# Two value passes in place of three for the 65-key tile of a cross-attention kernel

## The chip, the cores and the metric

The kernel runs on one core of one Trainium2 chip. The metric is the device time of a run in microseconds (us), the median over runs; less is better. A profiled execution of the same program gives the trace in which the rows below were read. Its engines are PE (TensorE's matmuls), PEld (TensorE's weight loads), DVE (VectorE), ACT (ScalarE), POOL (GpSimd) and SP (SyncE); the line numbers (L919) are those of the kernel's file.

## The reference

One layer: cross-attention of 256 latents over a context of 1601 tokens and the latents themselves, and then a mixture of experts. Cut to what matters here:

```python
# x: (4, 256, 512), ctx: (4, 1601, 512); 16 heads in 4 key/value groups, head size 96
hidden = concat([ctx, layernorm(x)], axis=1)          # 1857 keys
q = layernorm(x) @ Wq.T; k = hidden @ Wk.T; v = hidden @ Wv.T
attn = softmax(q @ k.T / sqrt(96), axis=-1)           # 4 heads of queries share a group's keys
x = x + (attn @ v) @ Wo.T
x = x + mean over the top 2 of 8 of relu(layernorm(x) @ W_e + b_e)
```

## The kernel before

Everything is float32. A product is made exact enough by splitting each operand into a high part that TensorE's reduced format (fp32r) holds and a low rest: `hi x hi + hi x lo + lo x hi`, three matmuls for each product (`three_passes`, `split_product`). ScalarE rounds (a Copy into the fp32r buffer), and VectorE or GpSimd subtracts to get the low part.

The kernel has three blocks with a barrier between them: norm and queries, attention, and output with experts. Attention runs over 4 batches. For each batch there is a projection stage (`project`): the hidden rows come in 5 chunks of up to 384 columns, keys are made for each chunk in 3 blocks, values in tiles of 128 keys; 30 items in all, and the last (the value tile with 65 keys) comes behind the first scores of the batch. The context of the next batch is rounded into the same buffer `work` (`split_h`: ScalarE L684, VectorE L764) that holds the exponentials, as soon as the last tiles' values have been read.

Then comes `attend`: 4 key/value groups x 15 key tiles, the first 14 of 128 keys and the last of 65 (1857 = 14 x 128 + 65). Step g of the 60 is one tile of one group, against 1024 queries (4 heads x 256) in two halves of 512 columns. TensorE's order at step g is: six score matmuls of tile g (L909 to L911), then six value matmuls of tile g - 2 (L919, in `values`), three for each half. In steps 3 to 12 of a group it also does jobs for the next group's maximum (L885), which VectorE reduces (L770). The values add up over a group's 15 tiles in the banks `o_ps`.

ScalarE turns the scores of tile g into exponentials twice (`exps`): L723 gives the high part into `work`, L724 the full value in place in the scores' banks; VectorE subtracts the two (`split_p`, L790), which gives the low part and frees the banks for the scores of tile g + 2. At g = 0 and g = 59 of a batch all this goes by halves.

At a turn to a new group ScalarE copies one half of the finished output out of `o_ps` (L733, in `attend`, in front of the exponentials of the new group's third tile) and VectorE the other (L802); the new group's first values wait for both (`o_copied`). Behind the exponentials of a group's first tile ScalarE also rounds the queries of the next group (L668, in groups 1 and 2 of 0 to 3), and GpSimd subtracts (L558). GpSimd's queue holds besides this the loads of context and queries and the product with the inverse sums (`norm`). In the last batch's last group ScalarE and VectorE also round pieces of the output weights (L744, L859), one behind each tile's exponentials.

Each engine works its own instruction list in the order written; engines wait for each other by semaphores only. The value projection's result is rounded by ScalarE (L708) and subtracted by VectorE (L815). Its 97th column per group is ones, set once by GpSimd's memsets, so that the values' product also gives the softmax sums.

## Time and profile before

| what | us |
|---|---|
| median of 3 runs (lowest, highest) | 1319.61 (1319.01, 1320.16) |
| the profiled execution's own time | 1318.83 |
| its span, first to last instruction | 1317.0 |
| TensorE busy in the span | 1272.4 |
| VectorE busy | 900.4 |
| ScalarE busy | 703.3 |
| GpSimd busy | 189.7 |

The profiled execution is 0.78 us below the median, and its span 1.8 us shorter than its own time. TensorE's matmuls overlap (one starts while the one before still drains), so its busy time says only that it has hardly a gap; its pace is read from the starts of its instructions. Of the span, attention takes from about 84 to 1131 us.

### The profile page before, as it was taken

What the parts mean: (1) busy time and instruction counts of PE and PEld (TensorE: products, weight loads), DVE (VectorE), ACT (ScalarE), POOL (GpSimd) and SP (SyncE); (2) the same over time, 40 slices, a digit from 0 to 9 for tenths busy, and PEclk for the clock granted to TensorE, in tenths of its full rate; (3) what the DMA queues carried; (4) which work ended last, traced back from release to release, by engine and by line L of the source; (5) the groups of instructions that cost most, each with busy time, mean ns of one, the idle gap of its engine ahead of it and who ended that gap; (6) DMA issues with size and microseconds to landing.
All of it is one profiled execution on the core that took longest, in us unless ns stands there. A gap on an engine that the chain in (4) does not pass through costs nothing. (4 is left out here: it accounts for less than half of the span.)

```text
span 1317.0 us, 15934 instructions
## 1 busy us (share of the span) xinstructions
PE 1272.4 (97%) x5936; PEld 1026.2 (78%) x5936; DVE 900.4 (68%) x1371; ACT 703.3 (53%) x885; POOL 189.7 (14%) x182
## 2 busy tenths in 40 slices
PE   7999999999999999999999999999999999999994
PEld 5889877777898777778987777789877777787773
DVE  7217787684577877845778768457788776776645
ACT  4334556657544566576445665763456658631431
POOL 4230001001110010011100100120001000022353
PEclk9999999999999999999999999999999999999897
DMA  6730001121430021214300200221101004865588
GB/s 219 250 117 20 13 1 52 51 90 46 169 107 13 1 68 35 90 48 175 99 13 1 85 10 25 75 82 32 61 1 37 1 25 122 270 222 194 182 299 281
DMA packets 72668, 121.25 MB, mean 92 GB/s; under 512 B 10479, under 2 KB 33007, under 8 KB 72592
## 3 DMA queue, kind: packets, MB, share of 16 engines
q1 hardware_dynamic: 60432, 83.65, 20.0%
q0 software_dynamic: 9008, 30.56, 6.9%
q10 hardware_dynamic: 3152, 6.03, 1.3%
q8 instruction: 48, 0.79, 0.2%
q14 instruction: 28, 0.23, 0.1%
HBM read 92.62 MB, written 48.49 MB: 107 GB/s over the span
## 5 line engine op out<-in xcount | busy, mean ns | idle before, releaser
L790 DVE TENSOR_TENSOR work<-banks,work 128x1024 fp32r<-128x1024 f32 (+3 forms) x248 | 294.7, 1188 | 170.9 <-ACT banks L724 162.0
L723 ACT ACTIVATE work<-banks 128x1024 fp32r<-128x1024 f32 (+3 forms) x248 | 247.2, 997 | 271.3 <-PE banks L911 271.3
L770 DVE TENSOR_REDUCE a_m_part<-banks 128x1 f32<-128x512 f32 (+1 forms) x512 | 311.5, 635 | 45.3 <-PE banks L885 41.0
L919 PE MATMUL banks<-work,values_hi 128*97 128x512 f32 (+1 forms) x960 | 302.0, 396 | 0.0
L724 ACT ACTIVATE banks<-banks 128x1024 f32<-128x1024 f32 (+3 forms) x248 | 245.9, 992 | 0.0
L885 PE MATMUL banks<-a_kt_hi,a_q_hi 96*128 96x512 f32 (+1 forms) x512 | 193.0, 384 | 4.2 <-DVE a_m_part L770 4.2
L919 PEld LDWEIGHTS banks<-work,values_hi 128*97 128x97 f32 (+1 forms) x960 | 154.3, 163 | 53.7 <-ACT group_result L733 2.2
L909 PE MATMUL banks<-a_q_hi,a_kt_hi 97*128 97x512 f32 (+1 forms) x480 | 190.5, 397 | 2.4 <-DVE work L790 2.4
L910 PE MATMUL banks<-a_q_lo,a_kt_hi 96*128 96x512 f32 (+1 forms) x480 | 190.3, 396 | 0.0
L911 PE MATMUL banks<-a_q_hi,a_kt_lo 96*128 96x512 f32 (+1 forms) x480 | 189.1, 394 | 0.0
L919 PE MATMUL banks<-work,values_lo 128*97 128x512 f32 (+1 forms) x480 | 188.9, 394 | 0.0
L30 PE MATMUL banks<-wv_hi,work 128*128 128x384 f32 (+1 forms) x480 | 138.5, 337 | 0.0
L885 PEld LDWEIGHTS banks<-a_kt_hi,a_q_hi 96*128 96x128 f32 x512 | 96.0, 188 | 35.8 <-DVE a_m_part L770 17.0
L30 PE MATMUL banks<-work,wk_hi 128*128 128x384 f32 (+1 forms) x480 | 120.8, 330 | 1.6 <-DVEq L756 1.6
L558 POOL TENSOR_TENSOR a_q_lo<-queries_landing,a_q_hi 96x1024 fp32r<-96x1024 f32 x16 | 40.2, 2514 | 562.9 <-ACT a_q_hi L668 562.8
L909 PEld LDWEIGHTS banks<-a_q_hi,a_kt_hi 97*128 97x128 f32 (+1 forms) x480 | 88.4, 184 | 31.4 <-issue 4.1
L911 PEld LDWEIGHTS banks<-a_q_hi,a_kt_lo 96*128 96x128 f32 (+1 forms) x480 | 89.6, 187 | 22.7
L910 PEld LDWEIGHTS banks<-a_q_lo,a_kt_hi 96*128 96x128 f32 (+1 forms) x480 | 89.7, 187 | 21.5
L919 PEld LDWEIGHTS banks<-work,values_lo 128*97 128x97 f32 (+1 forms) x480 | 77.8, 162 | 33.5
L30 PEld LDWEIGHTS banks<-work,wk_hi 128*128 128x128 f32 x480 | 86.6, 188 | 4.2 <-DVEq L756 2.0
L705 ACT ACTIVATE a_kt_hi<-banks 96x384 fp32r<-96x384 f32 (+1 forms) x120 | 57.1, 476 | 61.1 <-PE banks L30 59.1
L30 PEld LDWEIGHTS banks<-wv_hi,work 128*128 128x128 f32 (+1 forms) x480 | 86.7, 185 | 1.3
(191 smaller groups left out, 1469.7 us busy)
## 6 DMA issues: line engine op xcount, KB each, us to landing
slot_rows<-empty_slots SPq DMA_DIRECT2D x8, 2112.0 KB, 12.5
landing<-context_t POOLq DMA_DIRECT2D x14, 768.0 KB, 7.9
queries_t<-queries_leaving SPq DMA_DIRECT2D x24, 256.0 KB, 3.9
queries_landing<-queries_t POOLq DMA_DIRECT2D x16, 384.0 KB, 3.8
sums_spread<-softmax_sums SPq DMA_DIRECT2D x16, 384.0 KB, 3.2
attended_t<-group_result SPq DMA_DIRECT2D x16, 384.0 KB, 3.4
values_lo<-attended_t SPq DMA_DIRECT2D x8, 768.0 KB, 5.6
e_xg<-slot_rows SPq DMA_DIRECT2D x21, 264.0 KB, 3.9
```

The lines of the kernel that those rows point to most:

```text
L30: last = nc.tensor.matmul(out, stationary, moving, start=(n == 0), stop=(n == len(pairs) - 1))
L558: nc.gpsimd.tensor_tensor(q_lo[:, kv % 2, :], q_raw[:].rearrange("d g q -> d (g q)"), q_hi[0:HD, kv % 2, :], ALU.subtract).then_inc(q_spli ...
L705: nc.scalar.activation(kt_hi[dst, kv, s0:s0 + w], pr_ps[n % NB][src, 0:w], ACT.Copy).then_inc(pr_hi_done, 1)
L723: nc.scalar.activation(p_at(0, g)[0:m, cols], s_in[:, cols], ACT.Exp, scale=SCALE)
L724: nc.scalar.activation(s_in[:, cols], s_in[:, cols], ACT.Exp, scale=SCALE).then_inc(exp_done if whole else exp_half_done, 1)
L770: nc.vector.reduce_max(m_part[:, j, c:c + 1], m_ps[:, n % 2, 0:JOB_CHUNKS[c][1]], AX_X).then_inc(mm_reduced, 1)
L790: nc.vector.tensor_tensor(p_at(1, g)[0:m, cols], full[:, cols], p_at(0, g)[0:m, cols], ALU.subtract).then_inc(p_split if whole else p_half ...
L885: nc.tensor.matmul(m_ps[:, n % 2, 0:w], q_hi[0:HD, kv % 2, j * P:(j + 1) * P], kt_hi[0:HD, kv, s0:s0 + w], start=True, stop=True).then_inc ...
L909: nc.tensor.matmul(out, kt_hi[0:R, kv, keys], q_hi[0:R, kv % 2, cols], start=True, stop=False)
L910: nc.tensor.matmul(out, kt_hi[0:HD, kv, keys], q_lo[0:HD, kv % 2, cols], start=False, stop=False)
L911: return nc.tensor.matmul(out, kt_lo[0:HD, kv, keys], q_hi[0:HD, kv % 2, cols], start=False, stop=True)
L919: last = nc.tensor.matmul(o_ps[0:R, half, :], stationary, moving, start=(t == 0 and n == 0), stop=(t == NTL - 1 and n == 2))
```

## The change

For the 65-key tile, 65 rows of the 128 that TensorE sums over are in use. The change puts a part of the third pass into the empty rows. In the exponentials' buffers of this tile, rows 96 to 127 take copies of high exponentials: GpSimd copies keys 0 to 31 within the high buffer (`stack_hi`), ScalarE keys 32 to 63 from the high into the low buffer (behind `exps`). Both copies read SBUF. In the value buffers the same rows take the high values of the matching keys, written by ScalarE out of the projection's bank. The single key left over (index 64) is doubled: the hidden chunk of odd width gets one more column that repeats its last, so scores, exponentials and values have 66 rows, and row 65 carries the second product of that key. Rows 66 to 95 of the values are zero. Then two matmuls per half do what three did: high values x low buffer, low values x high buffer.

What it adds: 1 ScalarE and 1 GpSimd copy of 32 x 1024 for each group (two of 32 x 512 each at the last group of a batch), three more ScalarE instructions at the last value tile of a projection, one narrow column on ScalarE and on VectorE for each batch, six memsets once, and TensorE's waits for `hi_stacked` and `lo_stacked`. It also drops a memset of a one-element table with its wait (the exponential's table is loaded from a constant's first element), and in the output stage one semaphore takes the place of two (`std_done`, `id_done`) with the same order of waits. The scores of the last tile and its projection use 66 columns in place of 65.

```diff
...
+    QUARTER, ODD, UPPER = P // 4, P // 2, 3 * P // 4
+    TWICE = ODD + 1
...
+        def stacked(b, g, whole):
+
+            return b * (KV + 1) + g // NTL + (2 if g == NG - 1 and whole else 1)
...
+            def stack_hi(b, kv):
+                g = (kv + 1) * NTL - 1
+                for cols, whole in column_parts(g):
+                    if whole:
+                        pool.wait_ge(exp_done, b * NG + g + 1)
+                    else:
+                        pool.wait_ge(exp_half_done, halves(b, g))
+                    nc.gpsimd.tensor_copy(p_at(0, g)[UPPER:P, cols], p_at(0, g)[0:QUARTER, cols]).then_inc(hi_stacked, 1)
...
                     load_h(b, 1)
+                    stack_hi(before, KV - 1)
                     split_q(b, 0)
                     load_q(b, 1)
...
+                    nc.gpsimd.memset(v_hi[ODD:UPPER, NTL - 1, :, :].bitcast(F32), 0.0).then_inc(ones_set, 1)
...
+                    nc.gpsimd.memset(v_lo[UPPER:P, NTL - 1, :, HD:R].bitcast(F32), 1.0).then_inc(ones_set, 1)
+                    pool.wait_ge(ones_set, 9)
...
+                    if kv < KV - 1:
+                        stack_hi(b, kv)
 
             batch(0, None)
             for b in range(B - 1):
                 batch(b + 1, b)
+            stack_hi(B - 1, KV - 1)
...
+                    if w % 2:
+                        nc.scalar.activation(h_at(0, c)[:, part, w:w + 1], h_raw[:, c % 2, part, w - 1:w], ACT.Copy)
...
+                    elif is_last(i):
+                        v_ps = pr_ps[n % NB][:, 0:KVD].rearrange("p (k d) -> p k d", k=KV)
+                        act.wait_ge(ones_set, 9)
+                        nc.scalar.activation(v_lo[ODD:TWICE + 1, i, :, 0:HD], v_ps[ODD:TWICE + 1], ACT.Copy)
+                        nc.scalar.activation(v_lo[UPPER:P, i, :, 0:HD], v_ps[0:QUARTER], ACT.Copy)
+                        nc.scalar.activation(v_hi[UPPER:P, i, :, 0:HD], v_ps[QUARTER:ODD], ACT.Copy)
+                        nc.scalar.activation(v_hi[0:TWICE, i, :, 0:HD], v_ps[0:TWICE], ACT.Copy).then_inc(pr_hi_done, 2)
...
-                m = TILES[g % NTL][1]
+                t = g % NTL
+                m = TWICE + 1 if is_last(t) else P
...
+                    if is_last(t):
+                        if whole:
+                            act.wait_ge(exp_done, b * NG + g + 1)
+                        else:
+                            act.wait_ge(exp_half_done, halves(b, g))
+                        nc.scalar.activation(p_at(1, g)[UPPER:P, cols], p_at(0, g)[QUARTER:ODD, cols], ACT.Copy).then_inc(lo_stacked, 1)
...
-            def values(g, half):
+            def values(b, g, half):
                 kv, t = divmod(g, NTL)
-                m = TILES[t][1]
                 cols = slice(half * BANK, (half + 1) * BANK)
-                pairs = three_passes(v_hi[0:m, t, kv, :], v_lo[0:m, t, kv, :], p_at(0, g)[0:m, cols], p_at(1, g)[0:m, cols])
+                if is_last(t):
+                    whole = half == 1 or len(column_parts(g)) == 1
+                    pe.wait_ge(hi_stacked, stacked(b, g, whole))
+                    pe.wait_ge(lo_stacked, stacked(b, g, whole))
+                    pairs = ((v_hi[:, t, kv, :], p_at(1, g)[:, cols]), (v_lo[:, t, kv, :], p_at(0, g)[:, cols]))
+                else:
+                    pairs = three_passes(v_hi[:, t, kv, :], v_lo[:, t, kv, :], p_at(0, g)[:, cols], p_at(1, g)[:, cols])
                 for n, (stationary, moving) in enumerate(pairs):
                     last = nc.tensor.matmul(o_ps[0:R, half, :], stationary, moving,
-                                            start=(t == 0 and n == 0), stop=(t == NTL - 1 and n == 2))
+                                            start=(t == 0 and n == 0), stop=(is_last(t) and n == 1))
...
```

## Rows read from the trace of the kernel before

**Rows 1.** The page: busy us of TensorE, share of the span, instructions.
```profile
PE 1272.4 (97%) x5936; PEld 1026.2 (78%) x5936; DVE 900.4 (68%) x1371; ACT 703.3 (53%) x885; POOL 189.7 (14%) x182
```

**Rows 2.** TensorE at the first turn: start us, us, engine, line, operation.
```profile
206.14 0.62 PE L919 MATMUL banks<-work,values_hi 65*97 65x512 f32 x2
...
207.53 0.40 PE L909 MATMUL banks<-a_q_hi,a_kt_hi 97*128 97x512 f32 x1
...
208.94 0.63 PE L919 MATMUL banks<-work,values_hi 128*97 128x512 f32 x2
```

**Rows 3.** ScalarE at the same turn.
```profile
201.67 1.01 ACT L724 ACTIVATE banks<-banks 65x1024 f32<-65x1024 f32 x1
203.54 1.03 ACT L723 ACTIVATE work<-banks 128x1024 fp32r<-128x1024 f32 x1 [0.86 <-PE banks L911]
...
205.40 1.04 ACT L668 ACTIVATE a_q_hi<-queries_landing 96x1024 fp32r<-96x1024 f32 x1
...
208.20 0.59 ACT L733 ACTIVATE group_result<-banks 97x512 f32<-97x512 f32 x1
```

**Rows 4.** Who waited for whom, weight loads, 85 to 1131: us, times, longest.
```profile
PEld banks L919 <- ACT group_result L733: 2.2, 12, 0.2
```

**Rows 5.** Weight loads at the same turn.
```profile
208.84 0.26 PEld L919 LDWEIGHTS banks<-work,values_hi 128*97 128x97 f32 x2 [0.18 <-ACT group_result L733]
...
212.99 0.19 PEld L885 LDWEIGHTS banks<-a_kt_hi,a_q_hi 96*128 96x128 f32 x1 [0.43 <-DVE a_m_part L770]
```

**Rows 6.** ScalarE at the end of the first batch.
```profile
342.68 0.59 ACT L724 ACTIVATE banks<-banks 65x512 f32<-65x512 f32 x1
343.19 1.63 ACT L684 ACTIVATE work<-landing 128x768 fp32r<-128x768 f32 x2
```

**Rows 7.** VectorE there.
```profile
344.06 1.83 DVE L764 TENSOR_TENSOR work<-landing,work 128x768 fp32r<-128x768 f32 x2
346.94 1.76 DVE L764 TENSOR_TENSOR work<-landing,work 128x1536 fp32r<-128x1536 f32 x1 [1.06 <-ACT work L684]
```

**Rows 8.** Weight loads there.
```profile
345.07 0.30 PEld L30 LDWEIGHTS banks<-work,wk_hi 128*128 128x128 f32 x2 [0.21 <-DVE work L764]
```

**Rows 9.** ScalarE at the first batch's first scores.
```profile
156.50 0.49 ACT L708 ACTIVATE values_hi<-banks 65x384 fp32r<-65x384 f32 x1
157.83 1.02 ACT L723 ACTIVATE work<-banks 128x1024 fp32r<-128x1024 f32 x1 [0.84 <-PE banks L911]
```

**Rows 10.** VectorE there, at the turn, and beside GpSimd's product.
```profile
159.81 1.23 DVE L790 TENSOR_TENSOR work<-banks,work 128x1024 fp32r<-128x1024 f32 x1 [2.16 <-ACT banks L724]
...
208.34 1.21 DVE L790 TENSOR_TENSOR work<-banks,work 128x1024 fp32r<-128x1024 f32 x1
...
365.36 2.65 DVE L764 TENSOR_TENSOR work<-landing,work 128x1536 fp32r<-128x1536 f32 x1
```

**Rows 11.** TensorE at the first batch's fourth score tile.
```profile
161.18 0.48 PE L909 MATMUL banks<-a_q_hi,a_kt_hi 97*128 97x512 f32 x1 [0.60 <-DVE work L790]
```

**Rows 12.** Groups by line and shape: busy us, mean ns, idle before.
```profile
L705 ACT ACTIVATE a_kt_hi<-banks 32x384 fp32r<-32x384 f32 x48 | 23.3, 486 | 1.2
```

**Rows 13.** All engines at the end of attention.
```profile
1128.49 0.62 ACT L744 ACTIVATE values_hi<-values_lo 128x512 fp32r<-128x512 f32 x1
...
1129.20 0.68 DVE L859 TENSOR_TENSOR values_lo<-values_lo,values_hi 128x512 fp32r<-128x512 f32 x1
...
1130.22 0.40 PE L919 MATMUL banks<-work,values_lo 65*97 65x512 f32 x1
...
1131.33 0.47 PE L1818 MATMUL banks<-wk_hi,values_hi 128*128 128x512 f32 x1 [0.71 <-PEq L397]
```

**Rows 14.** Groups by line and shape, GpSimd's query split and a memset.
```profile
L558 POOL TENSOR_TENSOR a_q_lo<-queries_landing,a_q_hi 96x1024 fp32r<-96x1024 f32 x16 | 40.2, 2514 | 562.9 <-ACT a_q_hi L668 562.8
...
L583 POOL MEMSET a_kt_hi<- 1x7432 f32 x1 | 6.3, 6306 | 0.1
```

**Rows 15.** GpSimd in the second batch's projection.
```profile
364.01 2.39 POOL L563 TENSOR_TENSOR group_result<-group_result,sums_spread 96x1024 f32<-96x1024 f32 x1 [10.54 <-DMA sums_spread<-softmax_sums]
```

More of the change, by code:

```diff
@@ L368, in attention @@
     CREDIT = 3
+    QUARTER, ODD, UPPER = P // 4, P // 2, 3 * P // 4
+    TWICE = ODD + 1
+    assert TILES[-1][1] == ODD + 1 and SE == S + 1 and CHUNKS[-1][1] % P == ODD + 1
     assert NPR % 6 == 0 and NG % PSLOTS == 0 and KVD == CW and GQ == 2 * BANK and NJB % 2 == 0
@@ L445, in attention @@
         exp_half_done = sem("a_exp_half_done")
+        hi_stacked = sem("a_hi_stacked")
+        lo_stacked = sem("a_lo_stacked")
         p_split = sem("a_p_split")
@@ L533, in even, with is_last @@
             return w + w % 2
+        def is_last(t):
+            return t == NTL - 1
+        def stacked(b, g, whole):
+            return b * (KV + 1) + g // NTL + (2 if g == NG - 1 and whole else 1)
         H_PARTS_AHEAD = sum(len(h_parts(c)) for c in range(H_AHEAD))
@@ L691, in project @@
                 if before is None:
-                    act.wait_ge(table_set, 1)
-                    nc.scalar.activation(table[:], table[:], ACT.Exp)
+                    nc.scalar.activation(table[:], ident[0:1, 0:1], ACT.Exp)
                 for what, n, c, i, _jobs in projections():
@@ L756, in _ @@
             dve.sem_inc(h_split, CREDIT + H_PARTS_AHEAD)
-            nc.vector.memset(table[:], 0.0).then_inc(table_set, 1)
             dve.sem_inc(mm_reduced, CREDIT)
             def split_h(b, c):
-                w = even(CHUNKS[c][1])
+                w = CHUNKS[c][1]
                 for n, part in enumerate(h_parts(c)):
                     dve.wait_ge(h_hi_done, b * (NCH + 1) + (1 + n if c == 0 else c + 2))
+                    if w % 2:
+                        nc.vector.tensor_tensor(h_at(1, c)[:, part, w:w + 1], h_raw[:, c % 2, part, w - 1:w], h_at(0, c)[:, part, w - 1:w],
+                                                ALU.subtract)
                     nc.vector.tensor_tensor(h_at(1, c)[:, part, 0:w], h_raw[:, c % 2, part, 0:w], h_at(0, c)[:, part, 0:w],
@@ L905, in scores @@
                 s0, m = TILES[t]
+                m = even(m)
                 keys = slice(s0, s0 + m)
@@ L961, in project @@
                     else:
-                        m = TILES[i][1]
+                        m = even(TILES[i][1])
                         at = i % (CW // P) * P
@@ L1001, in attend @@
                             pe.wait_ge(o_copied, CREDIT + (b * KV + kv) * 2)
-                        values(g - 2, 0)
+                        values(b, g - 2, 0)
                         if g > NG:
@@ L1008, in attend @@
                             job(b, *later)
-                        values(g - 2, 1).then_inc(pv_done, 1)
+                        values(b, g - 2, 1).then_inc(pv_done, 1)
             project(0)
@@ L1793, in count @@
                 if n == 0:
-                    pe.wait_ge(id_done, 1)
+                    pe.wait_ge(std_and_id_done, 2)
                 if n >= 2:
```

24 lines of the change are left out of this document (16 added, 8 removed).

## The prediction

> **What bounds the kernel now.** I read four views. First the page: TensorE is busy 1272.4 of the 1317.0 us span [rows 1], so a stage with no TensorE gap is bound by it. Then TensorE's instructions in order of time around the turn from one key/value group to the next, where the 65-key tile lies. The six value matmuls of this tile start at 206.14 and the next line's first at 207.53 [rows 2]: 1.39 / 6 = 0.232 us each, the same pace as with 128 rows. So a matmul left out is worth 0.232 us if TensorE does not wait right behind it. The last two views are the list of waits and the other engines' timelines, to see what it would wait for. The tile comes 16 times (4 groups x 4 batches), at three kinds of places: 12 turns inside a batch, 3 ends of a batch followed by the next projection, and the end of attention.
>
> **At a turn.** The first values of the new group (208.94) may start only when both halves of the old output are copied out (o_copied). ScalarE copies one half, at 208.20 for 0.59 us, so until 208.79 [rows 2, 3]. The weight loads of L919 wait for that copy at all 12 turns, 2.2 us in total [rows 4]; here the first starts at 208.84, 0.05 after the copy's end [rows 5]. TensorE itself shows no gap there because its queue of streaming matmuls just covers the wait: the copy is on the edge. It cannot come earlier with fewer value matmuls, since ScalarE's sequence is set from before them: it starts at 203.54 when the scores of the new group's first tile are done, and goes exponentials, query rounding (205.40), exponentials, copy without a gap [rows 3].
>
> **Term 1: the saved passes.** 16 x 2 = 32 matmuls x 0.232 = 7.4 us. At the 12 turns two fewer matmuls (0.465 us) lie before the scores of tile 2, whose values wait for o_copied; what is saved is waited for. I take 0 there. At the turn without a query rounding (the last of each batch) ScalarE's second exponentials start on their scores, which precede the saved matmuls, so the copy is not earlier there either.
>
> **Term 2: ScalarE's copy at a turn.** It is 32 rows x 1024. The nearest rows say that rows do not matter (65 and 128 rows both near 1.02) and that a copy from SBUF takes 1.04, while such instructions follow each other every 0.93 (two from 203.54 to 205.40) [rows 3]. It waits for the end of the exponentials before it (201.67 + 1.01 = 202.68), so it starts near 202.72 and frees ScalarE at 203.66 to 203.76, against 203.54 now: 0.12 to 0.22 late. With a query rounding in the sequence (2 turns x 4 batches) this goes through to o_copied and to TensorE. Against it: TensorE's scores of tile 2 are done 0.465 earlier, so VectorE's split of that tile ends earlier, and that may shorten a job's wait for VectorE soon after (0.43 us at 212.99, most of it covered by streaming) [rows 5]; I count 0.1 of it. I take +0.05 x 8 = 0.4; ends -0.8 and +1.8. At the other four turns ScalarE idles before the second exponentials: 0.
>
> **Term 3: the ends of a batch.** Here ScalarE works on halves: four exponentials without a gap, the last at 342.68, and straight on to the rounding of the next batch's context, 343.19 [rows 6]. VectorE subtracts from 344.06 [rows 7], and the projection's first weight load waits for that to 345.07, with 0.21 us idle [rows 8]; TensorE itself has no gap. This is a second place exactly on the edge. The change puts two copies of 512 columns into this ScalarE sequence, each behind a wait for its own preceding instruction. The pace of 512-column instructions is 0.50 (342.68 to 343.19). The wait ends the overlap of 0.1 that neighbours have (0.59 long at a pace of 0.50 [rows 6]) and adds a few hundredths, as at 208.84: 0.62 to 0.75 each. So the rounding is 1.24 to 1.5 us late, and the subtraction and the projection with it. The two saved matmuls lie in front of this wait and bring nothing. VectorE, SP's output queue and GpSimd's loads for the new batch are behind, but all move with it. I take 1.3 x 3 = 3.9; ends 3.7 and 4.5.
>
> **Term 4: the value projection's last tile.** One ScalarE instruction (L708, 156.50, 0.49) becomes four of 384 columns per partition. They lie before the exponentials of the batch's second tile, which start at 157.83 after 0.84 us of idleness [rows 9]. VectorE splits these from 159.81 [rows 10], and TensorE waits for it, standing still 0.60 us before 161.18 [rows 11]; this is a true gap, in all 4 batches. Three more instructions cost 3 x 0.41 = 1.24 if they overlap, or 3 x 0.51 = 1.53 if they follow as the key pieces do (486 ns and 1.2 / 48 = 0.025 idle) [rows 12]. L708's successor can start at 156.91 to 157.01, so the delay is 156.95 + 1.24 - 157.83 = 0.36, or up to 0.67 with the slower pace; nothing behind it absorbs it. I take 0.5 x 4 = 2.0; ends 1.0 and 2.7.
>
> On this the Trainium skill speaks (ScalarE: Activation LUTs, What ACT_TABLE_LOAD costs): back-to-back ACTIVATEs overlap by about 93 ns. By that rule this term is an estimate of 0.36 x 4 = 1.4 us; the row of the key pieces shows no overlap, and would give 2.7. I go between because the new copies, like the second key piece, read partitions other than those they write.
>
> **Term 5: the end of attention.** ScalarE's last piece starts at 1128.49, VectorE's at 1129.20 for 0.68, and after the block's end TensorE goes on at 1131.33, 0.71 after its own last matmul of 1130.22 [rows 13]. With two copies the piece starts 1.2 later, VectorE ends near 1131.0 in place of 1129.88, which is past TensorE's 1130.62. +0.45; ends 0.2 and 0.8.
>
> **Term 6: GpSimd.** A one-input copy is not in the trace. Its bounds are the two-input operation (2514 ns for 1024 columns) and the memset (6306 ns for 7432, 0.85 ns each, so near 1.0 us) [rows 14]. I take 1.5, half that for 512 columns. At a turn it starts at 202.7 and the values of the tile start at 206.14: 3.4 us of cover, enough at both ends. At the end of a batch its second half starts near 343.9 and is done by 344.6 to 345.2, while the projection waits for ScalarE until 346.3: hidden by term 3. In its queue it stands behind loads that are issued long before and in front of the query split, which waits for ScalarE anyway. The six memsets and their waits run once, near 87 us, far ahead of the first scores: 0.
>
> The contention of the two engines has a row: VectorE's subtraction of two SBUF inputs took 2.65 us at 365.36 beside GpSimd's product of 364.01 to 366.40, and 1.76 without [rows 7, 10, 15]. The exponentials' split has one input in PSUM and took 1.21 us at 208.34 [rows 10], which ran beside GpSimd's query split. The Trainium skill has it as an exclusive lock of the shared port pair (SBUF — State Buffer, on the engine ports): an operation with two SBUF inputs waits for the whole GpSimd instruction. By that rule an estimate of 0 for us, as the half copies end just before the context's subtraction; if they ran 1 us longer it would be up to 1 us x 3.
>
> **Term 7: small edits.** The extra column of the odd chunk is one short instruction on ScalarE and one on VectorE (a job waits for VectorE there, with TensorE just covered): +0.3; ends 0 and 0.8. 66 columns in place of 65 change no pace. The table's memset and wait are gone and the two semaphores of the output stage are merged with the same order: 0.
>
> **The sum.** 0.4 + 3.9 + 2.0 + 0.45 + 0.3 = 7.05 us on the profiled execution's 1318.83 us (span 1317.0), so 1325.9; the median of the runs is 0.8 higher, 1326.6. All low ends give +4.1, all high ones +10.6: 1323.7 to 1330.2.
>
> **Rivals.**
> A. *The output copy does not hold the turns.* The L919 waits are only 0.18 each and TensorE shows no gap, so perhaps the order of two events and no limit. Then 12 x 0.465 = 5.6 is kept: +1.5, 1321.1. Against it: the copy's end and the release are 0.05 apart twelve times.
> B. *TensorE is the bound at all 16 places,* so that also the context's rounding is no limit: all 7.4 kept and terms 2, 3 and 5 gone, -7.4 + 2.3 = -5.1, 1314.5. It holds if ScalarE's rounding may start 1.3 later and the projection still follows on the last matmul. For it: TensorE is 97% busy [rows 1] and shows no gap at any of these places. Against it: the weight load already waited 0.21 [rows 8].
> C. *GpSimd's copy is slow,* since it moves data across partitions, twice the two-input price: 4.8 us against 3.4 of cover costs 1.4 x 12 = 17 more, and about 1 x 3 at the ends: 7 + 20 = 27, near 1347. It decides from 3.4 us on. Against it: nothing in the trace shows such a cost, nor excludes it.
>
> **Chances.** Forecast 0.76, A 0.10, B 0.07, C 0.07. Two tenths of a per cent, about what can be told from no change, are 2.6 us. A is within it; B is faster; the forecast and C are slower, less a little of the forecast's low edge. Faster 0.08, same 0.11, slower 0.81. The range reaches from A's time to just past the sum's high end, 1321 to 1331.
>
> **What would show it.** In the profile after: at a turn TensorE with a gap of about 0.5 us before the new group's first values, released by L733's successor; at a batch's start a gap of about 1.1 in place of 0.60 before the scores of the fourth tile; at a batch's end a TensorE gap of over a microsecond before the projection, released by VectorE's subtraction of the context; GpSimd's copies between 1.0 and 2.4 us. The prediction is wrong if the projection starts earlier than now relative to the last scores, if the turns have no gap, or if values of the 65-key tile wait for hi_stacked.

## The result and the profile after

The changed kernel takes 1331.33 us (median of 4 runs, 1329.62 to 1332.8), the kernel before 1319.31 beside it (4 runs, 1317.89 to 1320.16): a ratio of 1.0083 [1.0064, 1.0102]. It is slower by 0.8%; the prediction was 1326.6, with 1321 to 1331 as its range, so the median lies 0.3 us above the upper end. The profiled execution took 1332.8 us, with a span of 1331.0.

The page, busy time of the engines after:

```profile
PE 1270.2 (95%) x5904; PEld 1019.6 (77%) x5904; DVE 901.0 (68%) x1374; ACT 727.3 (55%) x921; POOL 208.6 (16%) x208
```

Against [rows 1] TensorE has the 32 matmuls less, but only 2.2 us less busy time in a span that is 14.0 us longer, so the loss is idle time. ScalarE has 24.0 us more work, GpSimd 18.9.

Where the idle time lies is in the list of waits, weight loads and matmuls from 85 to 1145 (us, times, longest):

```profile
PEld banks L979 <- ACT group_result L785: 9.7, 12, 0.9
...
PEld banks L30 <- DVE work L818: 4.7, 3, 1.6
...
PE banks L979 <- ACT group_result L785: 3.9, 8, 0.5
PE banks L964 <- DVE work L844: 3.5, 4, 0.9
...
PE banks L30 <- DVE work L818: 3.3, 3, 1.1
```

The wait of [rows 4] has grown from 2.2 to 9.7 us, and at 8 of the 12 turns TensorE itself now stands still, 0.5 each: these are the turns with a query rounding (at the other four it is 0.13). The two other new gaps are those of a batch's fourth score tile (0.9, [rows 11] had 0.60) and of the next projection (1.1, none before).

The first turn after, ScalarE, then TensorE, its weight load and GpSimd (start us, us, engine, line, operation, idle before):

```profile
203.75 1.01 ACT L770 ACTIVATE banks<-banks 66x1024 f32<-66x1024 f32 x1
204.79 1.06 ACT L777 ACTIVATE work<-work 32x1024 fp32r<-32x1024 f32 x1
205.87 1.03 ACT L769 ACTIVATE work<-banks 128x1024 fp32r<-128x1024 f32 x1
206.79 1.02 ACT L770 ACTIVATE banks<-banks 128x1024 f32<-128x1024 f32 x1
207.84 1.06 ACT L705 ACTIVATE a_q_hi<-queries_landing 96x1024 fp32r<-96x1024 f32 x1
...
210.65 0.58 ACT L785 ACTIVATE group_result<-banks 97x512 f32<-97x512 f32 x1
...
211.29 0.69 PE L979 MATMUL banks<-work,values_hi 128*97 128x512 f32 x2 [0.49 <-ACT group_result L785]
...
211.28 0.25 PEld L979 LDWEIGHTS banks<-work,values_hi 128*97 128x97 f32 x2 [0.92 <-ACT group_result L785]
...
204.82 1.03 POOL L579 CAST work<-work 32x1024 fp32r<-32x1024 f32 x1 [47.38 <-ACT banks L770]
```

Read it against [rows 3, 5]. From the 65-key tile's second exponentials to the next ones it was 201.67 to 203.54 = 1.87; it is 203.75 to 205.87 = 2.12, 0.25 more. From them to the weight load it was 7.17 (to 208.84); it is 7.53, 0.36 more. The other 0.11 is at the query rounding: 1.05 behind the exponentials before it, where it was 0.94. GpSimd's copy is done at 205.85, long before its values.

The end of the first batch after, ScalarE, VectorE, TensorE:

```profile
343.49 0.59 ACT L769 ACTIVATE work<-banks 66x512 fp32r<-66x512 f32 x1 [0.84 <-PE banks L966]
343.99 0.58 ACT L770 ACTIVATE banks<-banks 66x512 f32<-66x512 f32 x1
344.60 0.63 ACT L777 ACTIVATE work<-work 32x512 fp32r<-32x512 f32 x1
345.26 0.59 ACT L769 ACTIVATE work<-banks 66x512 fp32r<-66x512 f32 x1
345.75 0.58 ACT L770 ACTIVATE banks<-banks 66x512 f32<-66x512 f32 x1
346.37 0.63 ACT L777 ACTIVATE work<-work 32x512 fp32r<-32x512 f32 x1
347.02 2.96 ACT L723 ACTIVATE work<-landing 128x768 fp32r<-128x768 f32 x3
...
347.89 1.83 DVE L818 TENSOR_TENSOR work<-landing,work 128x768 fp32r<-128x768 f32 x2 [0.84 <-ACT work L723]
...
347.14 0.44 PE L979 MATMUL banks<-work,values_hi 128*97 128x512 f32 x1 [0.43 <-DVE work L844]
...
348.91 0.62 PE L30 MATMUL banks<-work,wk_hi 128*128 128x384 f32 x2 [1.09 <-DVE work L818]
```

Before, the four exponentials ran from 341.19 to the rounding of 343.19 [rows 6], and the projection's weight load came at 345.07: 3.88 behind the first. Now it comes 5.42 behind (343.49 to 348.91), 1.54 more. Each copy makes the way from its exponentials to the next instruction 1.27 (343.99 to 345.26, 345.75 to 347.02) in place of 0.51 (342.68 to 343.19): 0.76.

The first batch's value tile after, ScalarE and TensorE:

```profile
158.05 0.48 ACT L747 ACTIVATE values_lo<-banks 2x384 fp32r<-2x384 f32 x1
158.54 0.48 ACT L748 ACTIVATE values_lo<-banks 32x384 fp32r<-32x384 f32 x1
159.03 0.48 ACT L749 ACTIVATE values_hi<-banks 32x384 fp32r<-32x384 f32 x1
159.53 0.49 ACT L750 ACTIVATE values_hi<-banks 65x384 fp32r<-65x384 f32 x1
159.91 1.01 ACT L769 ACTIVATE work<-banks 128x1024 fp32r<-128x1024 f32 x1
...
163.24 0.47 PE L964 MATMUL banks<-a_q_hi,a_kt_hi 97*128 97x512 f32 x1 [0.87 <-DVE work L844]
```

The three new instructions follow each other every 0.49, without overlap, as the key pieces do [rows 12]. The Trainium skill (ScalarE: Activation LUTs, What ACT_TABLE_LOAD costs) has an overlap of about 93 ns for back-to-back instructions; these rows show none among the four, though the last of them overlaps with the exponentials by 0.11.

By stages, from the profiled executions (us; the projection's first matmul and the output stage's first matmul are the borders; "batch" is the distance of the first exponentials of neighbouring batches):

| kernel | span | front | attention | output | batch 1, 2, 3 |
|---|---|---|---|---|---|
| before | 1317.0 | 84.28 | 1047.05 | 185.67 | 261.79, 261.67, 261.83 |
| after | 1331.0 | 85.76 | 1055.30 | 189.94 | 263.89, 264.03, 264.11 |

So 8.25 of the 14.0 us lie in attention, where the change is, and 5.75 in the two other stages.

### The profile page after: what moved, and what is told of

It is laid out like the page before. It is cut to its first block and busy times, and to the rows that moved or that the text cites. A ratio compares the mean times of both kernels' runs of the same rounds, so it can differ in the third digit from the quotient of the medians.

```text
span 1331.0 us, 15967 instructions
## 1 busy us (share of the span) xinstructions
PE 1270.2 (95%) x5904; PEld 1019.6 (77%) x5904; DVE 901.0 (68%) x1374; ACT 727.3 (55%) x921; POOL 208.6 (16%) x208
## 5 line engine op out<-in xcount | busy, mean ns | idle before, releaser
L979 PE MATMUL banks<-work,values_hi 128*97 128x512 f32 x928 | 295.9, 397 | 6.2 <-ACT group_result L785 3.9
L979 PEld LDWEIGHTS banks<-work,values_hi 128*97 128x97 f32 x928 | 148.6, 163 | 63.7 <-ACT group_result L785 9.7
L979 PE MATMUL banks<-work,values_lo 128*97 128x512 f32 x480 | 189.1, 394 | 0.0
L979 PEld LDWEIGHTS banks<-work,values_lo 128*97 128x97 f32 x480 | 77.8, 162 | 33.2
L864 DVE TENSOR_TENSOR a_kt_lo<-banks,a_kt_hi 96x384 fp32r<-96x384 f32 (+1 forms) x120 | 64.9, 541 | 50.5 <-ACT a_kt_hi L743 48.4
L579 POOL CAST work<-work 32x1024 fp32r<-32x1024 f32 (+1 forms) x20 | 17.2, 862 | 464.3 <-ACT banks L770 464.3
```

Source lines behind the costliest of these rows:

```text
L864: nc.vector.tensor_tensor(kt_lo[dst, kv, s0:s0 + w], pr_ps[n % NB][src, 0:w], kt_hi[dst, kv, s0:s0 + w], ALU.subtract).then_inc(pr_split, 1)
L979: last = nc.tensor.matmul(o_ps[0:R, half, :], stationary, moving, start=(t == 0 and n == 0), stop=(is_last(t) and n == 1))
```

## The experiments

Twelve runs were made, in three lots, each timed in 5 rounds with the kernel before beside it. The stage table comes first, since all readings below use it. Its last five columns split the attention stage of the profiled execution, over all four batches, and give what each part is longer (+) or shorter (-) than before: the projections (to a batch's first exponentials), the value tile (from there to the exponentials of the batch's second tile), the 12 turns (from there to the first half exponentials of the batch's last tile), the 3 batch ends (from there to the next projection's first matmul) and the end of attention (to the output stage's first matmul).

| kernel | ratio to before [95%] | front | attention | output | projections | value tile | turns | batch ends | end |
|---|---|---|---|---|---|---|---|---|---|
| after | 1.0083 [1.0064, 1.0102] | 85.76 | 1055.30 | 189.94 | +0.39 | +1.92 | +0.92 | +4.33 | +0.69 |
| passes_only | 0.9986 [0.9971, 1.0] | 85.56 | 1044.96 | 187.68 | +0.49 | -0.02 | -1.44 | -0.28 | -0.84 |
| after_three_passes | 1.0068 [1.0043, 1.0093] | 85.78 | 1057.13 | 191.39 | +1.85 | +1.91 | +1.63 | +4.33 | +0.36 |
| scalar_copies_only | 1.0044 [1.0027, 1.006] | 85.45 | 1055.64 | 186.21 | +2.17 | -0.01 | +1.72 | +4.34 | +0.37 |
| both_on_gpsimd | 1.0036 [1.0022, 1.0051] | 84.25 | 1051.39 | 187.96 | +0.35 | +1.92 | -1.89 | +3.19 | +0.77 |
| gpsimd_and_vector_output | 1.0013 [0.9998, 1.0028] | 84.28 | 1049.01 | 189.21 | +0.81 | +1.93 | -4.97 | +3.20 | +0.99 |
| passes_vector_output | 0.9961 [0.9943, 0.9978] | 85.70 | 1042.33 | 185.57 | +0.37 | +0.01 | -3.98 | -0.27 | -0.85 |
| all_moved | 1.0001 [0.9987, 1.0016] | 85.29 | 1046.64 | 187.47 | +0.45 | -0.11 | -5.10 | +3.20 | +1.15 |
| no_batch_ends | 1.0045 [1.003, 1.0061] | 84.67 | 1053.12 | 186.71 | +2.96 | +1.90 | +0.86 | +0.06 | +0.29 |
| moved_no_batch_ends | 0.9995 [0.9982, 1.0007] | 84.55 | 1047.09 | 187.66 | +3.87 | -0.11 | -4.81 | +0.02 | +1.07 |
| before_merged_output | 0.9996 [0.9983, 1.001] | 85.71 | 1047.57 | 185.22 | +0.20 | 0.00 | +0.15 | +0.01 | +0.16 |
| after_again | 1.0079 [1.0056, 1.0101] | 84.84 | 1054.62 | 185.64 | +0.03 | +1.90 | +0.81 | +4.33 | +0.50 |
| after_third | 1.0063 [1.0049, 1.0078] | 85.87 | 1055.49 | 184.64 | +0.49 | +1.92 | +1.03 | +4.32 | +0.68 |

The parts repeat to 0.2 us between the profiles of after, except the projections, which no experiment meant to change. Four kernels (after_three_passes, scalar_copies_only, no_batch_ends, moved_no_batch_ends) have 1.9 to 3.9 us there, from two causes. The first is a short stretch at the lower clock level inside one projection of each. The window of after_three_passes (us, busy times and counts of PE, PEld, DVE, ACT, POOL, granted clock, DMA share, GB/s):

```profile
610.00:625.00 15.00, 13.94 (x68) 12.92 (x67) 9.40 (x12) 8.17 (x13) 5.81 (x5) 0.89 0.35 114
```

A mean of 0.89 over 15 us is some 3.4 us at the lower level, half of which is lost: 1.7 us, an estimate from that row.

The second cause is the contention that the prediction shows in [rows 7, 10, 15]: VectorE's subtraction of the context, 1.76 us by itself, meets GpSimd's product with the inverse sums. Here are the two in no_batch_ends, with the TensorE wait that follows:

```profile
366.67 3.75 DVE L816 TENSOR_TENSOR work<-landing,work 128x1536 fp32r<-128x1536 f32 x1
...
366.42 2.39 POOL L583 TENSOR_TENSOR group_result<-group_result,sums_spread 96x1024 f32<-96x1024 f32 x1 [11.72 <-DMA sums_spread<-softmax_sums]
...
371.20 0.50 PE L937 MATMUL banks<-a_kt_hi,a_q_hi 96*128 96x512 f32 x1 [2.18 <-DVE a_m_part L822]
```

In 41 of the 42 such meetings (3 in each of the 14 profiles) the subtraction ends 1.6 us behind the product's end, so its length depends on how late the product comes: 2.65 in before's first, 3.75 here. Over the three meetings it is 1.0 longer in no_batch_ends than in after, 1.8 longer in moved_no_batch_ends than in all_moved and 0.4 longer in scalar_copies_only than in before; with 1.7 for the stretch that is 2.7, 3.5 and 2.1, and the projections differ by 2.6, 3.4 and 2.2. What the experiments changed is therefore read from the four other parts.

**The passes alone.** The kernel before, with the first of the three passes of the 65-key tile left out. It leaves out high values times high exponentials of these 65 keys.

```diff
+                if t == NTL - 1:
+                    pairs = pairs[1:]
...
-                                            start=(t == 0 and n == 0), stop=(t == NTL - 1 and n == 2))
+                                            start=(t == 0 and n == 0), stop=(t == NTL - 1 and n == 1))
```

> The kernel before with two value matmuls in place of three on the 65-key tile, and nothing added (the product of high values and high exponentials of these keys is left out). Theory: the two matmuls lie in front of places where TensorE waits for ScalarE's output copy (12 turns) or for the next context's rounding (3 ends), so nearly nothing is won: 0 to -1.6 us, of which up to 0.14 at each of 8 turns because VectorE starts earlier on the jobs, and 0.4 at the end of attention. Rival: TensorE is the bound at these places, and 32 x 0.232 = 7.4 us are won.

Measured: 1319.34 us beside 1319.61; attention 2.1 us shorter, half a microsecond more than I expected. Its first turn, ScalarE and the weight load:

```profile
203.00 1.01 ACT L724 ACTIVATE banks<-banks 65x1024 f32<-65x1024 f32 x1
...
209.54 0.58 ACT L733 ACTIVATE group_result<-banks 97x512 f32<-97x512 f32 x1
...
210.18 0.25 PEld L921 LDWEIGHTS banks<-work,values_hi 128*97 128x97 f32 x2 [0.64 <-ACT group_result L733]
```

And its waits from 85 to 1140:

```profile
PE banks L921 <- ACT group_result L733: 2.6, 12, 0.2
...
PEld banks L30 <- DVE work L764: 2.0, 3, 0.7
```

The weight loads of the jobs in its list, behind that of before:

```profile
PEld banks L885 <- DVE a_m_part L770: 17.0, 44, 1.5
```

```profile
PEld banks L885 <- DVE a_m_part L770: 13.8, 36, 1.6
```

The sequence from 203.00 to 210.18 is 7.18, against 7.17 before: it doesn't move when the matmuls ahead of it are fewer. What they leave is a gap of 0.22 in TensorE at each of 12 turns. Of each turn's 0.465 some 0.2 is kept at the 8 turns with a query rounding: from the exponentials of a group's eleventh tile to those of the next group's it takes 0.18 to 0.26 less. At three of the four turns without one it is 0.03 (the fourth, in the last batch, is longer in this profile). Most of it comes from the jobs that follow the first values: they wait for VectorE 8 times less often than before. At the first turn the job at 212.99 had come 0.37 behind the matmul ahead of it; now the one at 214.17 comes 0.23 behind, the usual pace. At the batch ends the projection's weight load now waits 0.7 where it waited 0.2. So of 7.4 us of matmuls, 2.1 are gained, and rival B is refuted.

**The copies without the passes.** The changed kernel with three passes on the 65-key tile, all copies and waits kept; and the kernel before with only ScalarE's copies, waited for by TensorE (with the merged semaphores of the output stage).

```diff
                     pe.wait_ge(lo_stacked, stacked(b, g, whole))
-                    pairs = ((v_hi[:, t, kv, :], p_at(1, g)[:, cols]), (v_lo[:, t, kv, :], p_at(0, g)[:, cols]))
+                    m = TILES[t][1]
+                    pairs = three_passes(v_hi[0:m, t, kv, :], v_lo[0:m, t, kv, :], p_at(0, g)[0:m, cols], p_at(1, g)[0:m, cols])
```

> The changed kernel with its three value passes put back on the 65-key tile, all copies, waits and the longer value buffers kept (the copied rows are then not read). Theory: within 1 us of the changed kernel, since TensorE stands 0.49 us at a turn where it would now multiply, and 1.1 at a batch's end. Rival: 7.4 us slower than the changed kernel.

```diff
+                    if g % NTL == NTL - 1:
+                        if whole:
+                            act.wait_ge(exp_done, b * NG + g + 1)
+                        else:
+                            act.wait_ge(exp_half_done, halves(b, g))
+                        nc.scalar.activation(p_at(1, g)[96:P, cols], p_at(0, g)[32:64, cols], ACT.Copy).then_inc(lo_stacked, 1)
...
+                if t == NTL - 1:
+                    whole = half == 1 or len(column_parts(g)) == 1
+                    pe.wait_ge(lo_stacked, b * (KV + 1) + kv + (2 if g == NG - 1 and whole else 1))
```

> The kernel before with ScalarE's copies of 32 rows behind the 65-key tile's exponentials and TensorE's wait for them, three passes kept, one ScalarE instruction at the last value tile, no GpSimd copy. It also takes the output block with one semaphore for two. Theory: ScalarE's copies alone cost 3 x 1.4 to 1.5 us at the ends of a batch, 0.1 to 0.3 at each of 8 turns and 0.5 at the end of attention: 5.5 to 7.5 us over the kernel before. Rival: they are hidden in ScalarE's idle time and the cost comes from GpSimd or the value tile: under 2 us.

Measured: after_three_passes 1331.23 us, the same as after with two. Outside the projections its attention is 0.4 us longer than after's: 0.7 more at the turns, less the end. So the 32 matmuls bring less than half a microsecond once the copies are there. scalar_copies_only 1327.77; outside the projections its attention is 6.4 us longer than before's (1.7 at the turns, 4.3 at the batch ends, 0.4 at the end): this is what ScalarE's 20 copies cost by themselves, and it is within the 5.5 to 7.5 that I expected (the median is 8.2 above). Its gap at the projection:

```profile
PE banks L30 <- DVE work L771: 2.6, 3, 0.9
```

**The second copy on GpSimd.** The changed kernel with ScalarE's copy done by GpSimd, behind its own.

```diff
                     nc.gpsimd.tensor_copy(p_at(0, g)[UPPER:P, cols], p_at(0, g)[0:QUARTER, cols]).then_inc(hi_stacked, 1)
+                    pool.wait_ge(hi_stacked, stacked(b, g, whole))
+                    nc.gpsimd.tensor_copy(p_at(1, g)[UPPER:P, cols], p_at(0, g)[QUARTER:ODD, cols]).then_inc(lo_stacked, 1)
+                    pool.wait_ge(lo_stacked, stacked(b, g, whole))
...
-                    if is_last(t):
...
-                        nc.scalar.activation(p_at(1, g)[UPPER:P, cols], p_at(0, g)[QUARTER:ODD, cols], ACT.Copy).then_inc(lo_stacked, 1)
```

> The changed kernel with ScalarE's copy of the exponentials moved to GpSimd, behind GpSimd's own. GpSimd's copies took 1.03 us for 1024 columns and 0.61 for 512. Theory (ScalarE's copies set the price): attention, 1055.0 us long with the change and 1047.05 before, comes down to 1048 to 1050: the turns are back on the edge (and a job's wait is shorter), 0.3 x 4 stay for the value tile, and at a batch's end 0.1 to 0.6 x 3 stay, as the second half's two GpSimd copies end near when the projection may start and VectorE's subtraction of the context, with two SBUF inputs, has to wait for them. Rival: GpSimd's copies are what costs, and two of them make attention longer than 1056.

Measured: 1325.89 us; attention 1051.4, 3.9 less than after and 4.3 more than before, 1.4 above the upper end of what I expected. At the turns it did what it should (7.18 from exponentials to weight load, 202.29 to 209.47). The first batch's end, GpSimd, VectorE and TensorE:

```profile
342.53 0.61 POOL L579 CAST work<-work 32x512 fp32r<-32x512 f32 x1 [16.29 <-ACT banks L773]
343.20 0.61 POOL L581 CAST work<-work 32x512 fp32r<-32x512 f32 x1
343.87 0.61 POOL L579 CAST work<-work 32x512 fp32r<-32x512 f32 x1
344.55 1.22 POOL L581 CAST work<-work 32x512 fp32r<-32x512 f32 x1
...
344.26 2.31 DVE L815 TENSOR_TENSOR work<-landing,work 128x768 fp32r<-128x768 f32 x2
...
345.91 0.44 PE L976 MATMUL banks<-work,values_hi 128*97 128x512 f32 x1 [1.29 <-POOL work L581]
```

The fourth copy takes 1.22 in place of 0.61 beside VectorE's subtraction of two SBUF inputs, which itself takes 2.31 in place of 1.83; the last values wait 1.29 for the copy. The Trainium skill has the shared port pair of the two engines as an exclusive lock for a whole instruction (SBUF — State Buffer, SBUF: two separate sides). The trace agrees, if the two subtractions of the row are taken one by one. The first runs from 344.26 to 345.29. The copy starts inside it at 344.55, and ends 0.55 after the second subtraction has started, at 345.76. The second subtraction (345.21 to 346.57) is 1.36 long, where it was 0.95 before. Each is lengthened while the other goes on; a wait of this kind stands in a trace as a longer instruction, not as a later one. The batch ends are 3.2 us longer than before, where ScalarE's copies had made it 4.3, so most of that loss has changed into this one; I had expected 0.1 to 0.6 for each end, and it is 1.1.

**The output copy on VectorE.** Beside that, ScalarE's share of the output copy at a turn goes to VectorE; and the same in passes_only (with the same product left out as there).

```diff
-                    if t == 2 and kv > 0:
-                        act.wait_ge(pv_done, CREDIT + b * NG + kv * NTL)
-                        act.wait_ge(o_sb_free, CREDIT + b * KV + kv - 1)
-                        nc.scalar.activation(o_sb[:, BANK:], o_ps[0:R, 1, :], ACT.Copy).then_inc(o_copied, 1)
...
-                if kv < KV - 1:
-
-                    nc.vector.tensor_copy(o_sb[:, 0:BANK], o_ps[0:R, 0, :]).then_inc(o_copied, 1)
-                else:
+                if True:
                     nc.vector.tensor_copy(o_sb[:], o_ps[0:R, :, :].rearrange("p a n -> p (a n)")).then_inc(o_copied, 2)
```

> The same, and at the 12 turns VectorE copies the whole output (1.22 us for both halves) in place of one half each. Theory (the turns wait for ScalarE's output copy): the two saved matmuls count at last, 12 x 0.3 to 0.465 us, so attention is 1043 to 1046, below the kernel before. Rival: VectorE's longer copy holds the turn or its split behind it, and nothing more is won than in the run without it.

> The kernel before with two passes on the 65-key tile (the product of high values and high exponentials of these keys left out), nothing added, and VectorE copying the whole output at the turns. With two passes alone attention was 1044.96 us. Theory: 12 x 0.3 to 0.465 less, 1039.4 to 1041.4. Rival: unchanged or longer, because something else than ScalarE's output copy holds the turns.

Measured: gpsimd_and_vector_output 1323.05 us, attention 1049.0, 2.4 less than both_on_gpsimd. passes_vector_output 1315.90 beside 1320.55, attention 1042.3, 2.6 less than passes_only and 4.7 less than before. They are 3 and 1 us above the upper ends of what I expected. In passes_vector_output TensorE has no gap at the turns any more; only the weight load waits, in the list from 85 to 1140:

```profile
PEld banks L914 <- DVE group_result L797: 4.8, 12, 0.4
```

By the parts, the turns gain 3.1 us in the first and 2.5 in the second; 0.2 x 12 are the gaps of 0.22 seen in passes_only. So the order behind which the copy stood on ScalarE was the limit at the turns, and rival A, by which it was none, is refuted too. The move of the output copy alone, on the kernel before, was not run.

**All of it moved.** Beside the two moves above, two of the three new ScalarE instructions of the value tile are replaced by two GpSimd copies from the rounded values, once the projection is done.

```diff
+            def stack_values(b):
+                t = NTL - 1
+                pool.wait_ge(pr_hi_done, projected(b, NPR))
+                for n, (dst, rows) in enumerate(((v_lo, slice(0, QUARTER)), (v_hi, slice(QUARTER, ODD)))):
+                    nc.gpsimd.tensor_copy(dst[UPPER:P, t, :, :], v_hi[rows, t, :, :]).then_inc(ones_set, 1)
+                    pool.wait_ge(ones_set, 9 + 2 * b + n + 1)
...
-                        nc.scalar.activation(v_lo[UPPER:P, i, :, 0:HD], v_ps[0:QUARTER], ACT.Copy)
-                        nc.scalar.activation(v_hi[UPPER:P, i, :, 0:HD], v_ps[QUARTER:ODD], ACT.Copy)
```

> The second kernel of this call, and two of the three added ScalarE instructions of the value tile replaced by GpSimd copies within SBUF, off the path. Theory: the wait before a batch's fourth score tile, 0.60 us before and 0.88 with the change, is back under 0.75, so attention is 0.5 to 1.1 us shorter than in the second kernel of this call, 1042 to 1045, and the whole is 2 to 5 us below the kernel before. Rival: the wait stays at 0.88, since not these instructions lengthen it.

Measured: 1321.17 us, no difference from before; attention 1046.6. The gap of the fourth score tile is back at 0.6, in the list of waits:

```profile
PE banks L976 <- POOL work L588: 4.8, 4, 1.3
...
PE banks L961 <- DVE work L844: 2.4, 4, 0.6
```

Of the 2.4 us that this saves in attention, 2.0 lie in the value tile's part, 0.5 for each batch: this is what the value tile cost. The 1.3 at the batch ends stay, and keep it from the 1042 to 1045 that I expected.

**The batch ends undone.** after, and all_moved, with three passes and no copies at the last group of each batch.

```diff
-                    if is_last(t):
+                    if is_last(t) and g < NG - 1:
...
-            stack_hi(B - 1, KV - 1)
```

> The changed kernel, but at a batch's last group (4 of the 16 tiles) three passes and no copies, as before the change. Theory: the ends of a batch were 3 x 1.5 us and the end of attention 0.6 of the change's cost, so attention is 1049.5 to 1051 us (1055.0 with the change, 1047.05 before). Rival: the copies at the turns are the larger part, and attention stays over 1053.

> The kernel with all copies on GpSimd, the output copy on VectorE and the value tile's extra copies on GpSimd (attention 1046.6 us), but at a batch's last group three passes and no copies. Theory: the wait for GpSimd at the ends of a batch (1.28 us x 4, the last copy slowed to 1.22 us beside VectorE's subtraction) goes, and the 12 turns keep what they won, so attention is 1042 to 1043.5 us, 4 to 5 below the kernel before, and the whole is 3 to 5 below. Rival: without the shorter last tile the ends take back what the turns won, and the whole equals the kernel before.

Measured: no_batch_ends 1326.65 us, against after's 1328.56 in the same lot; attention 1053.1, above what I expected. But the batch ends themselves are undone: the first projection's weight load comes 3.99 behind the first half exponentials (342.42 to 346.41), where after had 5.42, and the part is +0.06 in place of +4.33. Outside the projections attention is 4.8 us shorter than after's. moved_no_batch_ends 1320.05; attention 1047.1. Outside the projections it is 3.0 shorter than all_moved's and 3.8 shorter than before's. With projections as long as before's, the two would have 1050.2 and 1043.2, both as expected. What takes the gain back are the projections, 2.6 and 3.4 us longer than in after and all_moved: the later meeting with GpSimd's product and the clock stretch, as above. Whether the product comes late because of the edit or only in these executions, one profile of each doesn't show.

Of moved_no_batch_ends's 3.8 us nothing is seen in the median (1320.05 beside 1320.30). Its 11 executions have a mean granted clock of 0.9908, the 23 of before in that lot 0.9923. By (1 - clock) x time, an estimate, that is 12.1 and 10.2 us lost, so the clock takes back some 1.9. Longer meetings of the two engines would account for the rest; this is argued and not shown.

**The merged semaphores, and the noise.** The kernel before with only the merged semaphores of the output stage, and after twice more, unchanged.

```diff
-        std_done = sem("o_std_done")
+        std_and_id_done = sem("o_std_and_id_done")
...
-                pool.wait_ge(id_done, n + 1)
+                pool.wait_ge(std_and_id_done, 2 * (n + 1))
```

> The kernel before with the changed output block (one semaphore for two) and nothing else. Theory: no difference, since every wait stands for the same instruction as before: the time of the kernel before within 2 us, output block 185.5 to 191 us as in all profiles so far. Rival: the merged semaphore is the 3 to 4 us by which the changed kernel's median lies above what attention explains.

> The changed kernel once more, beside the others on one chip. Its first profile had attention 8.2 us longer than before (the first projection's first matmul to the output stage's first), near the 7.05 forecast for all seven terms, and the other blocks 5.8 longer, of which 1.5 in front of attention, where the clock rose at 30.5 in place of 27.3 us. Theory: the change's cost is that of attention, so this run is 7 to 9 above the kernel before, and what was above that is scatter between executions. Rival: the output block is slower by itself, 3 to 4 us in every execution, and the whole stays 11 to 13 above.

> The changed kernel a third time, on this chip. Theory: attention 1054.6 to 1055.3 us as in both profiles; its total above the kernel before is 8 plus a scatter of the output block and of TensorE's granted clock (stretches of 3.4 us at half clock came in some executions of any kernel), so 8 to 12. Rival: the extra 3 to 4 us belong to the change: 11.5 to 12.5 again, and its output block is longer than that of the merged kernel of this call.

Measured: before_merged_output 1319.66 beside 1320.30, no effect. after_again 1331.32, 11.7 above before, where I had expected 7 to 9; after_third 1328.56, 8.3 above, within the 8 to 12 expected. The attention stage of after is 1055.3, 1054.6 and 1055.5 in three profiles, 7.6 to 8.4 above before. The output stage is 189.94, 185.64 and 184.64: it scatters by 5 us in one kernel. Windows of the output stage, first of before, then of after, whose output stage starts 9.7 us later (columns as above):

```profile
1210.00:1225.00 15.00, 12.04 (x49) 9.78 (x48) 10.65 (x44) 7.66 (x12) 7.48 (x14) 0.66 0.82 266
1225.00:1240.00 15.00, 14.73 (x66) 11.47 (x65) 11.45 (x16) 6.22 (x8) 0.28 (x1) 1.00 0.26 78
```

```profile
1225.00:1240.00 15.00, 10.98 (x46) 9.36 (x47) 9.36 (x37) 5.29 (x7) 4.18 (x9) 0.77 0.59 199
```

One of TensorE's instructions in that window of after:

```profile
1230.08 1.97 PE L1895 MATMUL banks<-identity_sb,e_xg_early 128*128 128x128 f32 x8 [3.66 <-DMA e_xg_early<-slot_rows]
```

The wait for this transfer is 3.66 here and absent in before's profile, but it is in passes_only's too (2.91), whose output stage is that of before. The granted clock is at its lower level for part of after's window, but no less in before, where it is 0.66 in the window from 1210. So the clock does not explain the longer output stage, and the wait is not the change's alone. The front is 84.3 to 85.9, in kernels with the same front too (before 84.28, before_merged_output 85.71).

## Why the prediction was right, and which terms were off

The forecast, slower by a half per cent, was right in sign and mechanism, and 1.2 us too small in attention. By stages:

| part | forecast | measured, and from what |
|---|---|---|
| turns (terms 1, 2) | 0.4 | 1.2: weight loads of the first batch, 161.15, 208.84, 258.06, 307.34 before and 163.21, 211.28, 260.65, 309.69 after: +0.38, +0.15, -0.24, sum 0.29, x 4 |
| batch ends (term 3) | 3.9 | 4.5: 307.34 to 345.07 before, 309.69 to 348.91 after, +1.49, x 3 |
| value tile and small edits (terms 4, 7) | 2.3 | 2.3: first projection matmul to fourth score tile, 76.88 before (84.27 to 161.15), 77.45 after (85.76 to 163.21), +0.57, x 4 |
| end of attention (term 5) | 0.45 | 0.64: last turn's weight load to the output stage's first matmul, 38.69 before (1092.64 to 1131.33), 39.33 after (1101.73 to 1141.06) |
| GpSimd's copies (term 6) | 0 | 0: 1.03 and 0.61 us, no wait for hi_stacked |
| sum | 7.05 | 8.6 by these marks, 8.25 by the whole stage |

These marks are those of the first batch, multiplied. Over all batches, by the parts of the stage table, it is 0.92 for the turns, 4.33 for the batch ends, 1.92 + 0.39 for the value tile and the projections, and 0.69 for the end: 8.25.

**Term 1** was 0 at the turns. In passes_only it is a gain of 1.4 us, about 0.2 at each of the 8 turns with a query rounding and next to nothing at the others: fewer matmuls bring next to nothing up to the new group's first values, as argued, but a little behind them, where VectorE's earlier split shortens a later wait. The prediction had counted 0.1 for this in term 2. **Term 2** had 0.12 to 0.22 of delay by the copy and the runs show 0.36, 0.25 at the exponentials and 0.11 at the query rounding; the same 0.11 is in scalar_copies_only (205.97 to 207.01) and absent in both_on_gpsimd (205.09 to 206.04), so the copy brings it, by what way I did not find. At the turns without rounding nothing is lost, as forecast. Net, term 2 was mis-sized: 0.12 to 0.19 at each turn with a rounding, where 0.05 was taken.

**Term 3** went by its upper bound: 0.76 for a copy where the prediction's ends were 0.62 and 0.75 and it took 0.65. A copy of 0.63 whose neighbours overlap on neither side costs its own length and the 0.1 of overlap it destroys. **Term 4** was right, 0.5 for each batch, and with 0.49 for an instruction where its ends had 0.41 and 0.51. all_moved took it away again. The GpSimd bound was safe: **term 6** took 1.5, it was 1.03, and rival C, at 4.8, is refuted. The forecast for a turn's gap (0.5), the fourth score tile's (1.1) and the projection's (over 1) stand beside 0.49, 0.87 and 1.09.

The prediction's median is 4.7 us below the first one measured, its attention 1.2 below. Shown is that attention accounts for 7.6 to 8.4 us; the rest, 0 to 4 by the three medians (12.0, 11.7, 8.3 above before), lies in the front and output stages, which scatter as much without any change. Whether a microsecond or two of it is due to the change stays open. The granted clock bears on it: after_again's executions have a mean of 0.9908 beside 0.9919 for before, after_third's 0.9926 beside 0.9923. With (1 - clock) x time taken off as lost, an estimate, the means are 8.9 and 8.5 us above before, so the 8.3 and 11.7 fit one cost of 8.5 to 9, though after_again's six executions scatter too much to show it.

Where the 7.4 us of saved matmuls went: 5.3 to waits that TensorE's streaming had just covered (passes_only), and the rest, with 8 us more, to ScalarE's 20 copies and 12 more instructions at the value tile. With nearly all of the new work moved off ScalarE (all_moved, moved_no_batch_ends) the kernel is as fast as before, at 1.0001 and 0.9995. None of the complete kernels beats it measurably; passes_vector_output does, by 0.4%, but it leaves the product out.

## What to carry to other kernels

A busy share of 97% doesn't make matmuls the price: a weight load that waits 0.2 us with no gap in TensorE marks a place where another engine's sequence sets the pace, and matmuls saved ahead of it become a gap. Before moving work to an engine, follow its sequence at the places where it runs without idle time into such a release; there each added instruction costs its full length and the overlap of its neighbours. If work must be added, put it on an engine whose output is waited for later, and look at what its neighbour on the SBUF ports does just then. Cut a stage at marks before judging an experiment by its length: here 4.8 us won at one place were half hidden by 2.6 us lost at another, where two engines met that nobody had touched.

## What the runs showed of the hardware

- A ScalarE copy from SBUF to other partitions takes 1.06 us for 32x1024 and 0.63 for 32x512, and behind a wait for its own preceding instruction it overlaps with neither neighbour (344.60 to 345.26 for 0.63).
- A GpSimd one-input copy takes 1.03 us for 32x1024 and 0.61 for 32x512, and 1.22 when it starts inside a VectorE subtraction of two SBUF inputs; two such subtractions go from 1.83 to 2.31.
- A VectorE subtraction of two SBUF inputs (128x1536, 1.76 us alone) that meets GpSimd's product ends 1.6 us behind the product's end in 41 of 42 cases, and so takes 2.4 to 3.75. In the 42nd, the last of no_batch_ends, it started first (895.14), took 1.76, and the product took 3.49 in place of 2.39.
- In 4 of 14 profiles the granted clock is at the lower of its two levels (1.2 in place of 2.4 GHz) for some 3.4 us in the middle of attention. In no_batch_ends, moved_no_batch_ends and scalar_copies_only this comes behind a TensorE wait of 2.18, 2.07 and 1.86 us for VectorE, where before's waits at that place are 1.0 to 1.2; waits of 1.72 and 2.04 in the first two have no such stretch behind them, and in after_three_passes the wait ahead of it was 0.9.
